# Reordering the work of one strip in a deformable convolution stage

### What does this kernel compute?

```python
def deform_conv3x3(x, offset, w, b):
    off = offset.reshape(B, K * K, 2, H, W)
    py = y0[None, None] + ky[None, :, None, None] + off[:, :, 0]
    px = x0[None, None] + kx[None, :, None, None] + off[:, :, 1]
    ...
    sampled = v00 * (1 - ly) * (1 - lx) + v01 * (1 - ly) * lx + v10 * ly * (1 - lx) + v11 * ly * lx
    out = jnp.einsum('bckhw,ock->bohw', sampled, w.reshape(w.shape[0], C, K * K))
    return out + b[None, :, None, None]
offset = conv3x3(x, w_off, b_off)
d_out = deform_conv3x3(x, offset, w_d, b_d)
out = jax.nn.relu(batchnorm(conv3x3(x, w1, b1), g1, beta1))
out = batchnorm(conv3x3(out, w2, b2), g2, beta2)
return jax.nn.relu(d_out + out)
...
x = x + _L1_conv_ref(_gn(x), ...)
```

### What does the change do?

Nothing is computed otherwise; the places of work among the nine taps move. PE multiplies the last tap of a strip behind the transposes of the first tap of the next strip; the offsets' product takes two parts at taps 0 and 1, their turning goes from tap 4 to 3, and the two convolutions from taps 5 and 8 to 2 and 6. ACT copies the window of taps a strip earlier, evicts the deform result behind the first copy of the next strip, and evicts convolutions behind the sample copies of taps 4 and 8. DVE does `positions` behind tap 4 instead of 5, and `combine` and `mix` earlier. SP asks for the window of taps before it stores tables.

```diff
--- before.py
+++ after.py
@@ -1484,16 +1484,16 @@
                     sp.sem_inc(spare, 1)
                     src = rows_of(y1, 2 * c + s // 4, u, 1) if second else rows_of(d["x1"], 2 * c + s // 4, u, 0)
                     sp.dma_start(window(conv_x[:, e], u), src).then_inc(conv_ld[e], 16)
+                if tables or s + 2 < STRIPS:
+                    sp.wait_ge(win_free, STRIPS * n + s + 1)
+                    sp.sem_inc(spare, 1)
+                    load_taps(n + 1 if s + 2 >= STRIPS else n, (s + 2) % STRIPS)
                 if tables:
                     if s == 0:
                         for q in range(2):
                             load_table(n, q)
                     for q in TABLE_STRIPS[s]:
                         store_table(n, q)
-                if tables or s + 2 < STRIPS:
-                    sp.wait_ge(win_free, STRIPS * n + s + 1)
-                    sp.sem_inc(spare, 1)
-                    load_taps(n + 1 if s + 2 >= STRIPS else n, (s + 2) % STRIPS)
 
             def load_table(n, q):
                 sp.wait_ge(tab_s, STRIPS * n + q + 1)
@@ -1532,10 +1532,10 @@
                 if part == 0:
                     pe.wait_ge(taps_s, st + 1)
                     pe.wait_ge(off_s, st + 1)
-                for t in range(3 * part, 3 * part + 3):
+                for t in range(5 * part, min(5 * part + 5, K)):
                     ins = nc.tensor.matmul(ps_off[:], w_off[:, t], taps[:, j, t % 3, t // 3 * W:(t // 3 + ROWS) * W],
                                            start=(t == 0), stop=(t == 8))
-                if part == 2:
+                if part == 1:
                     ins.then_inc(off_ps, 1)
 
             def turn_offsets(st):
@@ -1568,7 +1568,7 @@
             def slot(n, c, s, second, tables):
                 st, j = STRIPS * n + s, s % 2
 
-                def weigh(k):
+                def weigh(st, j, k):
                     pe.wait_ge(t_read, K * st + k + 3)
                     if k == 0:
                         pe.wait_ge(dcn_s, st + 2)
@@ -1581,24 +1581,27 @@
                         ins = nc.tensor.transpose(ps_t[:, (K * j + k) % 2, t * 128:(t + 1) * 128], samp[:, (K * j + k) % 3, t], ident[:])
                     ins.then_inc(t_ps, 1)
                     if k:
-                        weigh(k - 1)
+                        weigh(st, j, k - 1)
+                    elif s:
+                        weigh(st - 1, 1 - j, K - 1)
                     if not last(s, tables):
-                        if 1 <= k <= 3:
-                            offsets(st + 1, 1 - j, k - 1)
-                        if k == 4:
+                        if k < 2:
+                            offsets(st + 1, 1 - j, k)
+                        if k == 3:
                             turn_offsets(st + 1)
                     if tables:
-                        if k == 3 and len(TABLE_STRIPS[s]) > 0:
+                        if k == 4 and len(TABLE_STRIPS[s]) > 0:
                             turn_table(n, TABLE_STRIPS[s][0])
                         if k == 7 and len(TABLE_STRIPS[s]) > 1:
                             turn_table(n, TABLE_STRIPS[s][1])
-                    if k == 5:
+                    if k == 2:
                         conv(16 * n + 2 * s, 0, second)
-                    if k == 8:
+                    if k == 6:
                         conv(16 * n + 2 * s + 1, 1, second)
-                weigh(K - 1)
-
-            for part in range(3):
+                if s == STRIPS - 1:
+                    weigh(st, j, K - 1)
+
+            for part in range(2):
                 offsets(0, 0, part)
             turn_offsets(0)
             images(pe, slot)
@@ -1709,44 +1712,55 @@
                 st, i, j = STRIPS * n + s, STRIPS // 2 * n + s // 2, s % 2
                 strips = TABLE_STRIPS[s] if tables else ()
                 ci = 16 * n + 2 * s
+                def keep_dcn(st, i, j):
+                    act.wait_ge(o_ps, K * (st + 1) + 2)
+                    act.wait_ge(dcn_st[j], 16 * (i + 1))
+                    nc.scalar.activation(dcn[:, j], ps_o[:], ACT.Identity, bias=b_d[:]).then_inc(dcn_s, 1)
+
+                def store_dcn(st, j):
+                    act.wait_ge(dcn_s, st + 3)
+                    act.sem_inc(spare, 1)
+                    act.dma_start(d["dcn1"][ds(st, 1)].rearrange("a c n -> (a c) n"), dcn[:, j]).then_inc(dcn_st[j], 16)
+
                 for k in range(K):
-                    if k == 1 and s:
-                        evict(ci - 1, second)
-                    if k == 7:
-                        evict(ci, second)
-                    if k == 4 and len(strips) > 0:
-                        copy_table(n, strips[0])
-                    if k == 8 and len(strips) > 1:
-                        copy_table(n, strips[1])
                     act.wait_ge(t_ps, K * st + k + 3)
                     act.wait_ge(o_ps, K * st + k + 1)
                     nc.scalar.activation(samp_t[:, (K * j + k) % 2], ps_t[:, (K * j + k) % 2], ACT.Copy).then_inc(t_read, 1)
+                    if k == 0:
+                        norm(n, c, s, 0, second)
+                        if s:
+                            keep_dcn(st - 1, STRIPS // 2 * n + (s - 1) // 2, 1 - j)
+                    if k == 2 and not last(s, tables):
+                        copy_offsets(st + 1)
+                    if k == 4:
+                        evict(ci, second)
+                    if k == 8:
+                        evict(ci + 1, second)
                     if not (last(s, tables) and k >= K - 2):
                         first_corner(i, K * j + k + 2)
-                    if k == 0 and not last(s, tables):
-                        copy_taps(n + 1 if s == STRIPS - 1 else n, (s + 1) % STRIPS, STRIPS // 2 * n + (s + 1) // 2 + 1)
-                    if k == 1 and len(strips) > 0:
-                        normalize(n, strips[0])
-                    if k == 2:
-                        norm(n, c, s, 0, second)
+                    if k == 1:
+                        if s:
+                            store_dcn(st - 1, 1 - j)
+                        if len(strips) > 0:
+                            normalize(n, strips[0])
+                    if k == 2 and s:
+                        store(n, c, s - 1, 1, second)
                     if k == 3:
-                        if not last(s, tables):
-                            copy_offsets(st + 1)
-                        if s:
-                            store(n, c, s - 1, 1, second)
+                        norm(n, c, s, 1, second)
                     if k == 5:
+                        if len(strips) > 0:
+                            copy_table(n, strips[0])
                         if len(strips) > 1:
                             normalize(n, strips[1])
-                        norm(n, c, s, 1, second)
-                act.wait_ge(o_ps, K * (st + 1) + 2)
-                act.wait_ge(dcn_st[j], 16 * (i + 1))
-                nc.scalar.activation(dcn[:, j], ps_o[:], ACT.Identity, bias=b_d[:]).then_inc(dcn_s, 1)
-                act.wait_ge(dcn_s, st + 3)
-                act.sem_inc(spare, 1)
-                act.dma_start(d["dcn1"][ds(st, 1)].rearrange("a c n -> (a c) n"), dcn[:, j]).then_inc(dcn_st[j], 16)
-                store(n, c, s, 0, second)
+                    if k == 7:
+                        store(n, c, s, 0, second)
+                        if tables or s + 2 < STRIPS:
+                            copy_taps(n + 1 if s + 2 >= STRIPS else n, (s + 2) % STRIPS, STRIPS // 2 * n + s // 2 + 2)
+                    if k == 8 and len(strips) > 1:
+                        copy_table(n, strips[1])
                 if s == STRIPS - 1:
-                    evict(ci + 1, second)
+                    keep_dcn(st, i, j)
+                    store_dcn(st, j)
                     store(n, c, s, 1, second)
 
             def between():
@@ -1757,6 +1771,7 @@
             act.wait_ge(border, 7)
             copy_taps(0, 0, 1)
             copy_offsets(0)
+            copy_taps(0, 1, 1)
             first_corner(0, 0)
             first_corner(0, 1)
             images(act, slot, between)
@@ -1896,16 +1911,15 @@
                 ci = 16 * n + 2 * s
                 for k in range(K):
                     tap(i, j, k)
-                    if k == 1 and s:
+                    if k == 0 and s:
                         combine(n, c, s - 1, 1, second)
-                    if k == 3:
+                    if k == 1:
                         mix(ci, 0)
-                    if k == 5 and not last(s, tables):
+                    if k == 4 and not last(s, tables):
                         positions(st + 1, 1 - j, (s + 1) % STRIPS)
-                    if k == 6:
+                    if k == 5:
+                        combine(n, c, s, 0, second)
                         mix(ci + 1, 1)
-                    if k == 7:
-                        combine(n, c, s, 0, second)
                 if s == STRIPS - 1:
                     combine(n, c, s, 1, second)
 
```

### Where does the old version spend its time?

How to read it: one execution, slowest core, us unless ns; L and a number is a source line. 1 busy time by engine, 2 the same in 40 slices (tenths; PEclk the granted TensorE clock), 3 DMA queues, 4 the chain that set the end, 5 groups by cost and what they waited for, 6 DMA issues and landing times. The chain is left out here.

```text
span 8418.8 us, 206162 instructions
## 1 busy us (share of the span) xinstructions
PE 6719.8 (80%) x64859; PEld 4515.0 (54%) x64859; DVE 6666.5 (79%) x14740; ACT 4964.6 (59%) x9659; POOL 5276.8 (63%) x6320
## 2 busy tenths in 40 slices
PE   6699979999999999999989677777777677777770
PEld 2488857777777676766767433333333333333330
DVE  7687879888989888888889577777777777777773
ACT  3222278888989888888888544444444444444441
POOL 1111167777777777677777477676767676767760
PEclk8899989899999999899999788888888888888885
DMA  5444388788878788788878577777777777777768
GB/s 218 154 121 121 119 186 195 177 189 189 193 185 198 185 188 184 176 191 188 189 182 196 141 231 232 223 232 223 232 223 226 231 232 223 232 224 230 214 200 323
DMA packets 736828, 1682.83 MB, mean 200 GB/s; under 512 B 83765, under 2 KB 156727, under 8 KB 724095
## 3 DMA queue, kind: packets, MB, share of 16 engines
q1 hardware_dynamic: 490383, 871.11, 41.8%
q0 software_dynamic: 208496, 731.38, 28.6%
q10 hardware_dynamic: 36864, 67.13, 2.2%
HBM read 1441.40 MB, written 227.90 MB: 198 GB/s over the span
## 5 line engine op out<-in xcount | busy, mean ns | idle before, releaser
L1777 POOL DMA_INDIRECT f_got<-columns,f_index x2304 | 2347.0, 1019 | 1095.6 <-issue 744.1
L1862 DVE SCALAR_TENSOR_TENSOR f_samp<-f_got,f_wts,f_samp 128x128 f32<-128x128 f32 x6912 | 1952.9, 347 | 100.6 <-ACT f_samp L1650 21.5
L948 POOL TENSOR_TENSOR s_prodp<-s_prodp 128x384 f32<-128x384 f32 (+1 forms) x2048 | 1493.5, 729 | 718.1 <-DVE s_prodp L1197 498.6
L1025 PEld LDWEIGHTS s_ps_s<-s_fx,s_tent 64*128 64x128 f32 x24576 | 1582.9, 201 | 564.7 <-issue 312.6
L1025 PE MATMUL s_ps_s<-s_fx,s_tent 64*128 64x96 f32 x24576 | 1756.4, 293 | 134.6 <-issue 59.3
L1084 ACT ACTIVATE s_dist<-s_px,s_jcol 128x512 f32<-128x512 f32 x2304 | 1633.3, 709 | 48.0 <-issue 32.1
L1089 ACT ACTIVATE s_tent<-s_dist 128x512 f32<-128x512 f32 x2304 | 1429.3, 621 | 160.8 <-PE s_ps_s L1025 104.2
L1197 DVE TENSOR_TENSOR s_prod<-s_ps_s,s_roww 128x768 f32<-128x768 f32 x1280 | 1200.5, 950 | 198.6 <-PE s_ps_s L1025 169.2
L1210 DVE TENSOR_REDUCE s_samp<-s_prod 128x128 f32<-128x768 f32 x1280 | 1206.3, 943 | 0.0
L1197 DVE TENSOR_TENSOR s_prodp<-s_ps_s,s_roww 128x768 f32<-128x768 f32 x1024 | 972.8, 950 | 224.6 <-PE s_ps_s L1025 124.4
L1723 ACT ACTIVATE f_sampt<-f_ps_t 128x512 f32<-128x512 f32 x576 | 343.2, 596 | 1306.9 <-PE f_ps_t L1581 1235.6
(11 more groups left out here) (206 smaller groups left out, 8230.0 us busy)
## 6 DMA issues: line engine op xcount, KB each, us to landing
s_px<-px_pos SPq DMA_DIRECT2D x1152, 512.0 KB, 6.6
f_got<-columns,f_index POOLq DMA_INDIRECT x2304, 3.9
columns<-o_zeros POOLq DMA_DIRECT2D x64, 544.5 KB, 5.0
y<-f_y ACTq DMA_DIRECT2D x128, 256.0 KB, 4.3
columns<-f_turned SPq DMA_DIRECT2D x224, 128.0 KB
o_win<-off SPq DMA_DIRECT2D x66, 330.0 KB, 5.2
s_fx<-fx SPq DMA_DIRECT2D x128, 160.0 KB, 7.5
ym_pos<-o_ym POOLq DMA_DIRECT2D x65, 288.0 KB, 2.4
```

The source lines that it names most:

```text
L948: nc.gpsimd.tensor_tensor(row(to, wide), row(to, wide), row(by, wide), ALU.add).then_inc(add_s, 1)
L1025: ins = nc.tensor.matmul(at(slice(0, C)), tent[own, l % TENTS, t * 128:(t + 1) * 128], fx[own, j, r0:r0 + count, g:g + CPG], start=True, s ...
L1777: pool.indirect_dma_start(got[:, g, t], None, table, bass.IndirectOffsetOnAxis(index[:, j, q:q + 1], 1)).then_inc(got_ld[g], 16)
L1862: ins = nc.vector.scalar_tensor_tensor(out, src, w, out, ALU.mult, ALU.add)
```

### How fast was the old version?

| | before |
|---|---|
| median of three runs | 8421.39 us (8394.1 to 8426.62) |
| the profiled execution's own time | 8420.81 us |
| its span | 8418.8 us |
| busy over the span: PE, DVE, ACT, POOL | 80%, 79%, 59%, 63% |

### What was expected?

POOL's gathers were taken as the bound, 47.5 us a strip against 52.6; 5.2 us times 64 strips gives 333 us at most, less about 55 for new waits, so 8421 less 278 is 8143 us, range 8085 to 8240.

### What happened to the run time?

Run time stayed within half a per cent, down by 0.26%.

The kernel after the change takes 8384.51 us (median of 20 runs, 8361.84 to 8413.52), against 8411.36 us for the kernel before in 20 runs beside it: a ratio of 0.9974, 95% interval 0.9961 to 0.9986. The change gained 27 us, where 278 us were forecast, and the time lies outside the range of 8085 to 8240 us.

The account below looks back on a forecast made before the run.

Parts of the forecast that it names:

- the term for new waits: Deform stage: about 55 us of the 333 left for small new waits from moved loads, ACT's tap 0 normalization and denser transfers.
- strongest way to a slower kernel: SP's queue delivers the convolution's window after table stores, ACT blocks at tap 0: 2 us a strip longer, 8550 us; slower 0.03.
- within 0.5% of before: Whole kernel: the case of a time within 0.5% of the kernel before, chance 0.04.
- the gathers set the pace before: Deform stage: POOL's stream of gathers sets the pace, 902 us of the 1000, with DVE and PE below it.
- POOL can go no lower than about 47.5 us a strip: Deform stage: POOL's floor from gathers and issue gaps is 47.5 us a strip, against 52.6 us now.
- The gap of 0.3 us: POOL: a gap of about 0.3 us before every gather even when nothing is waited for, 205 us for all 684.
- The chain through the last product: Second convolution ahead of last product delays ACT, DVE's combine and positions; removing it saves at most 5.2 us a strip.
- Positions a tap earlier: DVE: positions, placed after tap 5, come too late; a tap earlier helps nearly remove POOL's stall, including 82.0 us for positions.
- denser transfers: DMA: their share is 0.75 already, and denser transfers bring small new waits, part of the 55 us.

### Why was the prediction wrong?

The prediction said: POOL's gathers set the pace of the deform stage at 47.5 us a strip, the 5.2 us above that come from one chain (PE puts the second convolution ahead of the last product, ACT waits for that product and evicts the convolution late, DVE stands at the combine, the next positions are late, POOL waits), the change cuts that chain, and about 278 of 333 us are won. It was 27 us.

- **The step that failed is the term for new waits, 55 us of the 333. The main cause of the small gain is that, in the new order, two other waits stand on the same path, and they ate what the removed one gave.** The first is a late transfer. SP stores the second table of a strip once ACT has turned it, at tap 8, and requests the next strip's convolution windows behind those stores. The new order has ACT normalize the first window at tap 0 instead of tap 2. ACT then stood for 142.1 us in 15 waits, 83.7 for windows of `x` and 58.4 for those of `y`, up to 11.7 us each, with the eviction of the deform sum, first corners and sample copies behind it. With the second store alone put behind those requests, the kernel took 8262.15 us against 8400.67 before, 112 us better than the change as it stood; the two late strips of an image, each behind a strip that stores two parts of the table, fell from 56.4 and 57.4 us to 49.9 and 49.6. The prediction named this as its strongest way to a slower kernel, 2 us on every strip, but left only 55 us for it and all other new waits together in its sum. It hit two strips of eight, with 4.0 and 6.0 us against before, and the other six gained as much, so the kernel came out within 0.5% of before, to which the prediction gave 0.04.
- **The second is a convolution in PE's queue.** It stands between the transposes of tap 6 and those of tap 7, which follow 8.6 us later in the mean of all strips of the kernel after. Behind the latter ACT copies the sample and only then weighs the first corner of the next strip's tap 0. DVE has two taps, 7 us, to bridge this, and waits about 4.1 us at each strip's first tap. Before the change the convolution stood at the end of the strip, and DVE's combine and mix lay between the last taps. With that block cut from twelve products to four, on top of the moved store, the kernel took 8058.43 us, 206 us better again, and POOL ran at 47.2 us a strip with hardly a wait. This run takes work out of PE as well as time out of its queue, so it shows where the remaining time stands, and not that another place for the convolution would win all of it. When ACT's order was turned so that first corners come before the copies, DVE's wait moved from the first corners (110.5 us in a millisecond) to the combine (101.3 us) and the kernel gained only 26 us, hardly clear of noise: the delay sits in PE's queue, not where DVE happens to feel it.
- **Part of that delay is PE's clock, of which the prediction said nothing.** In the kernel after PE is idle for 4.35 us in the mean before the transposes of tap 6, and from there to tap 7 its granted clock was 0.76 of full speed. (Before the change it was idle for 3.35 us before those of tap 8, and the clock was 0.79 from there to the next strip, so a lowered clock at this place is not new.) The same work with the first convolution, from tap 2 to tap 3, ran at 1.00 in 6.5 us. So about 2 of the 8.6 us go with the clock. DVE's wait follows it: over the whole stage of the kernel with the store moved, and without the last strips of the images, strips with a clock of 0.80 to 0.82 there were followed by 3.6 to 3.8 us at the next first tap, and strips with 0.68 to 0.70 by 4.9 to 5.2. No run changed the clock alone.
- **That the gathers set the pace before was wrong.** POOL's busy time and gaps, 902 us of 1000, made it look like the bound. But next to nothing waited for a gather to land (ACT, 11.8 us in 8 waits in the whole stage), and with a quarter of the gathers left out the kernel before took 8381.54 us instead of 8400.67. DVE's work and its stand at the combine, 753.6 and 191.8 us, fill 945 of the 1000 us, so the pace was that of the loop of DVE, PE and ACT through this stand; POOL's waits for positions were its slack, a result of the pace and no cost in it. With fewer gathers these waits grew from 82.0 to 194.0 us, and those for slots from 25.9 to 122.5.
- **That POOL can go no lower than about 47.5 us a strip was right.** The gap of 0.3 us was a little under what its row gives, 196.2 us over 617, but with hardly a wait left it measured 0.30 us (211.5 over 694). The bound was reached as soon as the waits above were gone: 47.2 us a strip with the second convolution block cut, and no less, 47.4 us, with both. The error was to count the way from 52.6 us down to that floor as the yield of removing one wait. POOL's idle time says how much could be won if every wait on the other engines' loop went, not what the change wins.
- **The chain through the last product was right in its mechanism.** ACT's wait for the deform sum fell from 125.7 to 3.4 us and DVE's at the combine from 191.8 to 20.8 us in a millisecond. Its yield was mis-sized: strips without a late window shortened by 1.2 to 1.5 us, from about 51.4 to 50.1, not by 5.2.
- Positions a tap earlier did not shorten POOL's wait for them, 84.8 against 82.0 us. They now wait 1.8 us a strip for the turned offsets, which stand behind the first convolution in PE's queue. No run moved the positions alone.

The window's late landing has a second part beside its late request. A window for which ACT stood 11.7 us landed 8.4 us after its request, and between 5500 and 6500 us the median of all windows of `x` rose from 4.7 us before to 6.5 us after. Over the stage of the kernel after, 84 windows requested within 12 us behind a table's transfer took 6.9 us in the median and the 42 others 4.5 us. The Trainium skill, "DMA: Bandwidth & Descriptors", section "Queues, rings and completion order", says that SP owns one row of rings and that "On each SDMA engine descriptors are consumed in ring order", so that a window requested behind the four transfers of a table would wait for their descriptors as well. The trace agrees as far as the slower landing goes, 6.9 against 4.5 us; no run here took the queue apart from the request's time or from the other traffic.

What stays open: where exactly the change as a whole gained its 27 us. The mean strip of the two profiled executions is the same within 0.1 us (52.6 us from the first to the last strip in both), and the two spans differ by 21 us. Of these 13 us lie behind the start of the last strip: that end took 262 and 263 us in the two traces of the old order and 249 to 253 us in the six of the new. The 9 us ahead of the stage are within what the traces scatter there. No run moved the second convolution to another tap at full size, and none cut it in the kernel before, where it stood ahead of ACT's evictions as well, so how much of the 206 us comes from its new place is not shown.

### What carries over to other kernels?

Before an engine's busy time and gaps are taken for the bound, look who waits for it. If nobody waits for its results, its own waits are slack, and their length does not say what a change wins. In a loop over several in-order engines a wait taken out at one place is worth only its size less the next one on the same loop; lay the other engines' programs beside the new order, tap by tap, and compare what each queue holds between two hand-overs with what its neighbour has to do meanwhile. When a consumer moves earlier, follow its operand back to the request: a load two steps ahead in the source can stand behind a store that only the end of the previous round releases.

### What did the runs show of the hardware?

- The issue of gathers is very even: 953 and 955 ns of POOL in the median, in the kernel before and after, and a gap of 0.30 us ahead of most. With the second convolution block cut, 762 of them in a millisecond, at 254 GB/s and a DMA share of 0.82, took 1005 ns in the mean, against 1019 ns at 227 GB/s and 0.75. The prediction had left part of its 55 us for denser transfers; POOL was not slowed by them.
- At the end of one strip of the kernel with the store moved, PE had been idle for 4.34 us and then ran at a granted clock of 0.50: the four transposes of tap 6 took 1.12 us, against 0.60 us for those of tap 7 at 1.00, and six products of the convolution took 2.77 us at first and 1.46 at the end.
- With PE's work cut in both convolution blocks (654.7 us busy in the millisecond) its mean granted clock was 0.78 of full speed; with the second block alone cut (697.2 us busy) it was 0.85. The two kernels took the same time, 8064.53 and 8058.43 us, since PE no longer set it.
